# A fourth staging buffer for the weight units, other places for x and context, and another order of the beginning and of GpSimd's work, in a cross-attention and mixture-of-experts kernel

**Profiler page.** One profiled execution on the slowest core, in us unless ns is written; L12 is line 12 of the kernel. 1 busy time (PEld: TensorE's weight loads), 2 busy tenths in 40 slices (PEclk: granted clock), 3 DMA queues, 4 the chain that ended last, 5 costly groups with the idle time before them and its releaser, 6 DMA issues.

```text
span 415.7 us, 8537 instructions
## 1 busy us (share of the span) xinstructions
PE 349.7 (84%) x2598; PEld 277.7 (67%) x2598; DVE 265.3 (64%) x723; ACT 188.2 (45%) x325; POOL 132.4 (32%) x132
## 2 busy tenths in 40 slices
PE   7878789979576892278996989999999999999990
PEld 3445557646264572157883878889889889899870
DVE  4234858988838147676682788666766776677570
ACT  1457668688274562524330423334325434443420
POOL 7300030176137212530327124222223213312412
PEclk9899979999969577568998899999999999999996
DMA  7990763582435503351323244433333425324222
GB/s 252 318 308 1 238 204 103 170 289 75 131 134 157 148 0 127 127 155 26 42 63 93 25 65 66 61 44 52 40 53 53 54 48 59 45 47 64 29 28 25
DMA packets 51063, 41.80 MB, mean 101 GB/s; under 512 B 28493, under 2 KB 46478, under 8 KB 50894
## 3 DMA queue, kind: packets, MB, share of 16 engines
q1 hardware_dynamic: 40750, 27.36, 23.7%
q0 software_dynamic: 7872, 11.77, 16.0%
q10 hardware_dynamic: 2400, 2.13, 1.5%
HBM read 22.28 MB, written 13.86 MB: 87 GB/s over the span
## 4 chain that ended last, share of the span: by engine, by line
PE 55%; DVE 14%; DMA 11%; issue 6%; POOL 4%; ACT 4%; another core or an unknown queue 2%; SPq 1%; POOLq 0%; ACTq 0%; DVEq 0%
PE o_ps L778 22%; PE s_ps L760 13%; PE t_ps L760 11%; DMA wr_sb<-WrT 5%; DMA staged<-W2T 4%; DVE w1l L1076 3%; PE s_ps L645 3%; PE o_ps L664 3%; POOL rows L518 2%; PE proj L678 1%; DMA staged<-W1T 1%; DVE w2l L1076 1%; POOL rstd L490 1%; DVE negmax L1034 1%
## 5 line engine op out<-in xcount | busy, mean ns | idle before, releaser
L556 POOL DMA_INDIRECT out<-y,xm x39 | 61.1, 1567 | 135.4 <-DVE y L1302 131.1
L778 PE MATMUL o_ps<-w2l,gh 128*128 x312 | 86.0, 276 | 1.6 <-issue 1.5
L778 PE MATMUL o_ps<-w2h,gh 128*128 x312 | 86.0, 276 | 1.5 <-issue 1.5
L778 PE MATMUL o_ps<-w2h,gl 128*128 x312 | 86.1, 276 | 0.7 <-issue 0.7
L946 ACT ACTIVATE g<-s_ps,b_sb,down 128x256 f32<-128x256 f32 (+1 forms) x96 | 44.6, 526 | 84.4 <-PE s_ps L760 66.8
L1275 DVE TENSOR_SCALAR gh<-g,up 128x512 f16<-128x512 f32 x78 | 39.2, 503 | 48.5 <-ACT g L946 41.6
L946 ACT ACTIVATE g<-t_ps,b_sb,down 128x256 f32<-128x256 f32 (+1 forms) x88 | 41.7, 532 | 47.2 <-PE t_ps L760 37.1
L760 PE MATMUL s_ps<-xT,w1h 128*128 128x256 f16 (+1 forms) x384 | 52.6, 264 | 11.9 <-DVE w2l L1076 10.7
L1277 DVE SCALAR_TENSOR_TENSOR gl<-g,up,gh 128x512 f16<-128x512 f32 x78 | 58.6, 752 | 2.8
L518 POOL DMA_INDIRECT rows<-send,place x32 | 33.9, 1058 | 44.2 <-DVE place L1140 36.0
L760 PE MATMUL t_ps<-xT,w1h 128*128 128x256 f16 (+1 forms) x352 | 47.1, 258 | 0.0
(11 more groups left out here) (202 smaller groups left out, 515.6 us busy)
## 6 DMA issues: line engine op xcount, KB each, us to landing
staged<-W1T SPq DMA_DIRECT2D x8, 1024.0 KB, 6.1
staged<-W2T SPq DMA_DIRECT2D x6, 1024.0 KB, 6.0
rows<-send POOLq DMA_DIRECT2D x8, 260.0 KB, 8.0
w2l<-W2T SPq DMA_DIRECT2D x2, 1024.0 KB, 9.9
x_own<-x SPq DMA_DIRECT2D x3, 512.0 KB, 5.8
out<-x_own ACTq DMA_DIRECT2D x3, 512.0 KB
b_sb<-b SPq DMA_DIRECT2D x1, 1024.0 KB, 5.0
out<-y,xm POOLq DMA_INDIRECT x39
```

Of the source, the lines that this page charges most:

```text
L556: pool.indirect_dma_start(out=out, out_offset=bass.IndirectOffsetOnAxis(ap=xm[:, t % MB, r, META - 1:META].bitcast(I32), axis=0), in_=y2[: ...
L778: i = nc.tensor.matmul(y_ps[n % 2][:, 0:D], l[:, t % 2, m, r * P:(r + 1) * P], w[:, bass.ds(e, 1), m * D:(m + 1) * D].rearrange("p a n -> ...
```

**Starting point.**

| what | value |
|---|---|
| median of the runs | 417.97 us |
| profiled execution: own time, span | 417.42 us, 415.7 us |
| PE, DVE, ACT, POOL busy, of the span | 84%, 64%, 45%, 32% |
| first scores of sequence 0 start | 24.35 us |
| first matmul of the expert stage starts | 179.57 us |
| PE busy in 18 to 57, 57 to 93, 93 to 129, 129 to 169 us | 31.06 of 39, 32.45 of 36, 27.84 of 36, 26.11 of 40 us |
| granted clock of PE in these four | 0.92, 0.99, 0.86, 0.72 |
| DVE busy in these four | 22.19, 28.74, 25.94, 18.31 us |
| PE busy and granted clock, 200 to 416 us | 199.41 of 216 us, 0.97 |
| share of time of the DMA engines, 0 to 24 us | 0.94 |

**Computes.**

```python
# x: (4, 512, 256), ctx: (4, 512, 192)
def attention(image, text):                      # image = layernorm(x)
    query = image @ Wq + bq                      # 256 -> 256
    key   = text @ Wk + bk                       # 192 -> 256
    value = text @ Wv + bv
    weights = softmax(query @ key.T / 16)
    return weights @ value

def ffn(h):                                      # h = layernorm(x), 8 experts, top 2
    probs = softmax(h @ Wr.T)
    top_v, top_i = top_k(probs, 2); top_v /= sum(top_v)
    return sum over e of w_e * (gelu(h @ W1[e].T + b1[e]) @ W2[e].T + b2[e])   # hidden 1024

x = x + attention(layernorm(x), ctx)
x = x + ffn(layernorm(x))
```

**Modification.** There are four staging buffers for all units (and the fifth place for unit 4 alone), so unit u waits for `low` of unit 0, 1, 2, 3, 5, 6, 7, 8, 9, 10, 11 where u is 5 to 15; before it was 0 to 3 for units 4 to 7, 4 to 6 for 8 to 10, and 8 to 12 for 11 to 15. One x buffer and one context buffer move into halves of the last two experts. The router weights' wait goes from ahead of the first scores to the logits. The first value chunks go between the fold and the queries, with five matmuls on a constant tile. The order of ScalarE's squares and highs, of GpSimd's pads, roots and sends, and of VectorE's scales changes.

```diff
-RING = 3
-STAGE = [u % (RING + 1) for u in range(E)] + [(u - E) % RING for u in range(E, UNITS)]
+RING = 4
+STAGE = list(range(RING + 1)) + [(u - RING - 1) % RING for u in range(RING + 1, UNITS)]
+WARM2 = 5
...
-        ctx_sb = [w2l[:, E - 1, :]..., ctx_own]
-        x_sb = [x_own[:, 0, :, :], w2h[:, E - 2, :]..., x_own[:, 1, :, :]]
+        ctx_sb = [w[:, e, :]... for w, e in ((w1h, E - 2), (w2l, E - 1))]
+        x_sb = [x_own[:]] + [w[:, e, :]... for w, e in ((w2h, E - 2), (w1h, E - 1))]
...  SyncE
             load_unit(0)
             load_unit(1)
+            load_x(1)
             sp.dma_start(wr_sb[:], ...)
-            load_x(1)
             load_unit(2)
             load_unit(3)
             load_ctx(1)
             load_unit(4)
+            sp.wait_ge(proj_full, uses["qb", 0, 0] + 1)
             load_x(2)
-            load_unit(5)
-            load_ctx(2)
-            for u in range(6, UNITS):
-                if u == 9:
+            for u in range(5, UNITS):
+                load_unit(u)
+                if u == 6:
+                    load_ctx(2)
+                if u == 8:
                     load_x(3)
                 if u == 10:
                     load_ctx(3)
-                load_unit(u)
...  GpSimd
             rsqrt(0, 0, ln_var, ln_rstd)
-            (eight pads of the regions, one of the output)
             for b in range(B):
                 if b:
                     split_rows(b - 1)
-                if b >= 2:
-                    send_rows(b - 2, 1, range(0, 2))
                 if not last:
                     rsqrt(0, b + 1, ln_var, ln_rstd)
-                if b >= 2:
-                    send_rows(b - 2, 1, range(2, QT))
+                if not b:
+                    (eight pads of the regions, one of the output)
                 if b:
                     second_over_first(b - 1)
                     send_rows(b - 1, 0)
                 if not last:
                     rsqrt(1, b, ln2_var, ln2_rstd)
-            send_rows(B - 2, 1)
+                if b:
+                    send_rows(b - 1, 1)
...  TensorE
-            pe.wait_ge(consts, 1)
             fold()
+            values(0, range(0, 1))
+            pe.wait_ge(consts, 1)
+            keep_warm(WARM2)
             turn_x(0)
+            values(0, range(1, 3))
             queries(0)
-            values(0)
-            pe.wait_ge(wr_in, 16)
+            values(0, range(3, KT))
             for b in range(B):
                 scores(b, 0)
                 scores(b, 1)
                 if b:
+                    add_all(2 * b)
                     turn_normal(b - 1)
                 turn_probs(b, 0)
-                add_all(2 * b)
+                if not b:
+                    add_all(0)
...  ScalarE, b > 0: square(u + 2) and high(u), high(u + 1) change places
-                square(u + 2)
+                high(u)  (b > 0) or square(2)
...
-                    high(u)
-                    high(u + 1)
+                    square(u + 2)
+                high(u + 1)
                 soft(b, 3)
...
                 take_turned(b, 3)
+                if last:
+                    act.wait_ge(stored, 16 * (B - 1))
+                else:
+                    square(u + 4)
+                high(u + 2)
                 if not last:
-                    square(u + 4)
-                    high(u + 2)
                     values(b + 1)
-                    high(u + 3)
-                    store(b)
+                high(u + 3)
+                store(b)
+                if not last:
                     square(u + 5)
...  VectorE
             ln1_moments(0)
+            ln1_apply(0)
             query_bias()
-            ln1_apply(0)
...
                 residual(b, 2)
-                if not last:
-                    scale(2 * b + 1)
+                scale(2 * b + 1)
...
-            scale(E - 1)
+            early_table()
             aggregate(1, B - 1, stats2_ready, ln2_var)
-            early_table()
             low(UNITS - 2)
             low(UNITS - 1)
```

More of the change, by code:

```diff
@@ L109, in steps @@
         return [(name, b, k) for k in range(count)]
-    order = steps("a", 0, DC) + steps("qb", 0, 1) + steps("xt", 0, DC)
-    order += steps("q", 0, DC) + steps("v", 0, KT)
+    values = steps("v", 0, KT)
+    order = steps("a", 0, DC) + steps("qb", 0, 1) + values[0:1] + steps("xt", 0, DC)
+    order += values[1:3] + steps("q", 0, DC) + values[3:4]
     for b in range(B):
+        order += steps("sum", 2 * b, 1)
         if b:
             order += steps("x2t", b - 1, DC)
-        order += steps("sum", 2 * b, 1)
         if b:
@@ L204, in build @@
         wr_sb = sb("wr_sb", [P, DC, E])
-        x_own = sb("x_own", [P, XBUF - 1, QT, D])
+        x_own = sb("x_own", [P, QT, D])
         xn2 = sb("xn2", [P, QT, D])
@@ L231, in build @@
         staged = sa("staged", [P, RING, DC * M])
-        ctx_own = sa("ctx_own", [P, 2, LK])
         qT = sa("qT", [P, DC, LQ])
@@ L242, in build @@
         rowinv = sa("rowinv", [P, NT])
-        ctx_sb = [w2l[:, E - 1, :].bitcast(F32).rearrange("p (c n) -> p c n", c=2), ctx_own]
-        x_sb = [x_own[:, 0, :, :], w2h[:, E - 2, :].bitcast(F32).rearrange("p (q d) -> p q d", q=QT), x_own[:, 1, :, :]]
+        ctx_sb = [w[:, e, :].bitcast(F32).rearrange("p (c n) -> p c n", c=2) for w, e in ((w1h, E - 2), (w2l, E - 1))]
+        x_sb = [x_own[:]] + [w[:, e, :].bitcast(F32).rearrange("p (q d) -> p q d", q=QT) for w, e in ((w2h, E - 2), (w1h, E - 1))]
         stages = [staged[:, k, :] for k in range(RING)]
@@ L522, in _ @@
             rsqrt(0, 0, ln_var, ln_rstd)
[L523 to L528, removed]
             for b in range(B):
@@ L533, in _ @@
                     split_rows(b - 1)
-                if b >= 2:
-                    send_rows(b - 2, 1, range(0, 2))
                 if not last:
                     rsqrt(0, b + 1, ln_var, ln_rstd)
-                if b >= 2:
-                    send_rows(b - 2, 1, range(2, QT))
+                if not b:
+                    pool.wait_ge(prep, 5)
+                    for e in range(E):
+                        pool.dma_start(rows[e * REGION:e * REGION + TR, :].rearrange("(h p) d -> p h d", p=P),
+                                       send[0][:, 0:2, :]).then_inc(pads_set, 16)
+                    pool.dma_start(out[N:N + TR, :].rearrange("(h p) d -> p h d", p=P),
+                                   send[0][:, 0:2, 0:D]).then_inc(spare_set, 16)
                 if b:
@@ L604, in fold, with values @@
                 i.then_inc(proj_full, 1)
-            def values(b):
+            def values(b, chunks=range(KT)):
                 pe.wait_ge(ctx_in[b % 2], 32 * (b // 2 + 1))
-                for k in range(KT):
+                for k in chunks:
                     bank = begin(("v", b, k))
@@ L672, in logits @@
             def logits(b):
+                pe.wait_ge(wr_in, 16)
                 bank = begin(("logits", b, 0))
@@ L703, in add_all, with keep_warm @@
                                  start=True, stop=True).then_inc(proj_full, 1)
-            pe.wait_ge(consts, 1)
+            def keep_warm(n):
+                for k in range(n):
+                    nc.tensor.matmul(o_ps[0][:], busy[:, 0:P], busy[:], start=True, stop=True)
             fold()
[L707 to L710, removed]
             pe.wait_ge(wv_in, 32)
             pe.wait_ge(ones_row, 2)
-            values(0)
-            pe.wait_ge(wr_in, 16)
+            values(0, range(0, 1))
+            pe.wait_ge(consts, 1)
+            keep_warm(WARM2)
+            turn_x(0)
+            values(0, range(1, 3))
+            pe.wait_ge(qb_ready, 1)
+            queries(0)
+            values(0, range(3, KT))
             pe.wait_ge(b1q_ready, 1)
-            pe.wait_ge(qb_ready, 1)
             for b in range(B):
@@ L886, in _ @@
             square(0)
-            square(1)
             for b in range(B):
@@ L891, in _ @@
                 soft(b, 0)
+                if not b:
+                    square(1)
                 soft(b, 1)
@@ L895, in _ @@
                 take_turned(b, 0)
-                square(u + 2)
+                if b:
+                    high(u)
+                else:
+                    square(2)
                 if b:
@@ L901, in _ @@
                 if b:
-                    high(u)
-                    high(u + 1)
-                else:
-                    square(u + 3)
+                    square(u + 2)
+                else:
+                    high(0)
+                high(u + 1)
                 soft(b, 3)
@@ L909, in _ @@
                 take_turned(b, 2)
[L910 to L914, removed]
+                square(u + 3)
                 if not last:
@@ L917, in _ @@
                 take_turned(b, 3)
+                if last:
+                    act.wait_ge(stored, 16 * (B - 1))
+                else:
+                    square(u + 4)
+                high(u + 2)
                 if not last:
-                    square(u + 4)
-                    high(u + 2)
```

(19 more changed lines are left out.)

**Predicted.** TensorE was taken to bound most of the first stage, stopped by ScalarE's waits for late units. Gains of 12.6, 3 and 4.8 us make 20.4; less 3 returned, 17.4 us faster: 400.5 us, range 393.5 to 408.

**After the run.** Faster: a run takes 6.0% less time than it did.

The kernel after takes 393.44 us, the median of 10 runs (391.27 to 394.64); the kernel before takes 418.02 us in the same comparison. The ratio is 0.9403, 95% interval 0.9372 to 0.9434: 24.6 us faster.

The account below looks back on a forecast made before the run.

Parts of the forecast that it names:

- a unit would wait for an earlier `low`: First stage: with four staging buffers a unit waits for a `low` ten or more us earlier, more than the waits.
- the stops of 7.16 and 5.49 us would vanish: First stage: TensorE's two idle times behind late unit loads should go, with ScalarE's waits for units.
- about 12.6 us together: First stage: gain counted for the vanishing of TensorE's idle times of 7.16 and 5.49 us.
- the strongest way to a slower kernel: First stage: waits only change place, denser TensorE work lowers the later clock; 421 us; chance of over 0.2% slower 0.04.
- some 3 us: VectorE and GpSimd, busier per us once the waits are gone, give back this much of the gain.
- sequence 0 at 3 us: Load at 43.96 us, 4.88 us long, becomes unit 4's free start; 3 us counted as gain.
- the beginning at 4.8 us: Start of the kernel: first scores begin near 19.5 us instead of 24.35, 4.8 us earlier.
- moves only with the places: Path from first send to first expert matmul, 16.8 us: follows the places of sequence 2, otherwise unchanged.
- The third wait for a unit: End of the first stage: removing the last wait for a unit brings little, as sends follow sequence 2's places.
- the early last scale: End of the first stage: moving the last scale earlier brings little, as sends follow sequence 2's places.
- the same 236 us: After the start of the expert stage: time expected unchanged at 236 us.

**Why the prediction was right in its mechanism and too small in its size.**

The main cause of the 24.6 us is that the 1 MB weight units, which the first stage loads into staging buffers and turns into float16 pairs, arrive in time. With three staging buffers, ScalarE, which works in program order, waited for a unit in front of the softmax steps, TensorE stopped for 7.16 and 5.49 us, and then ran at half its clock for 5 and 13 us more. With the new staging alone, put into the kernel before, the time fell from 418.19 to 401.6 us; with the old staging put back into the kernel after, it rose from 393.44 to 412.06 us. So the staging is worth 16.6 to 18.6 us. The second cause is the beginning: with the old one put back the kernel took 397.96 us, 4.5 us more. The remaining 1.5 to 3.5 us (24.6 less 4.5 and less 18.6 or 16.6) were not tried by themselves; they are the new orders of ScalarE, GpSimd and VectorE or their interplay with the rest, and lie within the uncertainty of the 16.6.

Step by step:

- The prediction said that a unit would wait for an earlier `low` (VectorE's step that frees a staging buffer) and that the stops of 7.16 and 5.49 us would vanish. They did. ScalarE's longest wait for a unit in sequences 2 and 3 is 1.62 us after, where it was 8.84 us.
- The step that failed is the term for this, "about 12.6 us together". It was the length of the two stops and left out what TensorE does after them. Its granted clock was 0.50 from 117 to 122 us and 0.51 from 137 to 150 us, with TensorE busy in all of the 5 us and in 12.85 of the 13. At full clock that work would take about half, so the low clock cost about 9 us (an estimate: half of 18). That the clock cost time was shown on the chip: 52 constant matmuls put into the two stops of the kernel before, with no wait for a unit changed, kept the clock behind them at 1.00 and made the kernel 7.7 us faster (3 to 11 by its interval). By the Trainium skill, page "TensorE: Matmul & The Clock Gate", section "What's actually happening", the lower clock is the default and recent activity releases it; the trace agrees, since the filled stop alone made the difference between 0.51 and 1.00. The prediction had the clock only as the strongest way to a slower kernel, "TensorE's denser first stage lowers the clock granted later"; in sequences 2 and 3 it rose from 0.82 to 0.97.
- In sequences 2 and 3, up to the first send, the change itself brought 16.1 us: for the same matmuls TensorE was idle for 8.5 us less and busy for 7.6 us less. The second part is the term that was missing. It is less than the estimate of 9 us, as the clock was still 0.90 in 96 to 113 us. It is not the staging's alone either: with the new staging alone, and with the old beginning put back, TensorE's clock was low for about 4 us where sequence 2 begins (0.54 and 0.50) behind only 1.85 us of idle time, which did not happen in the kernel after. Why is open.
- The prediction gave back "some 3 us" for busier engines. Of the 12.65 us of stops 4.2 us came back as idle time of TensorE (12.65 less 8.5). There are two new stops: 3.25 us in sequence 2, behind VectorE, and 2.36 us in sequence 3, behind ScalarE, which VectorE had made late. Ahead of both stands a `low` of VectorE that took 5.85 us instead of 2.48 while GpSimd split rows. That the long `low` makes these stops is read from the trace and was not tried.
- It put sequence 0 at 3 us; it gained 2.4, and with the old staging put back it lost 4.0 again. It put the beginning at 4.8 us by a start of the scores near 19.5 us; they started at 18.43 us, 5.9 us earlier, and the old beginning in the kernel after cost 4.5 us. What share the pads, the order of TensorE's steps and the router weights have was not told apart.
- It said that the path from the first send of sequence 2 to the first expert matmul, 16.8 us, moves only with the places. It is 17.1 us after. The sends came 24.9 us earlier, and the expert stage 24.6. The third wait for a unit (7.32 us on PE) and the early last scale brought nothing of their own, as it said: with the old staging put back this wait was there again, 7.29 us, and the path was 16.0 us; in the kernel after the last `low` was done at about 149 us, 5.5 us ahead of the rows. In the traces of all six kernels the path is between 16.0 and 17.5 us.
- It said that the expert stage takes the same 236 us: 236.1 before, 236.6 after.

So the missing 7.6 us of the clock were met by an error of the other sign, 1.2 us too little given back. With 1.1 us more in the beginning and 0.5 in sequence 1, 0.6 less in sequence 0, and 0.8 lost in the path behind the first send and in the expert stage, these make 6.6 of the 7 us between 400.5 and 393.44.

**What to carry to other kernels.**

A stop of TensorE can cost more than its own length: read the granted clock of the windows behind it and add half of the time spent busy at 0.5, as an upper estimate (9 us here; filling the stops gave 7.7). Before buffers are moved, constant matmuls in a stop tell in one run what the clock behind it is worth. When a stage is relieved, name the path that binds next and measure its length, here eight sends and two transfers of 17 us, since it says which of the other repairs are worth nothing.

**What the runs showed of the hardware.**

The clock took unequal times to come back. In the kernel before it rose to 0.87 in 122 to 124 us, after some 5 us of work, but stayed at 0.50 from 139 to 148 us with TensorE busy in every microsecond, and was 0.70 in 148 to 151 us. Windows of the kernel before:

```profile
122.00:124.00 2.00, 2.00 (x9) 1.69 (x8) 1.10 (x9) 1.15 (x1) 1.27 (x2) 0.87 0.19 67
```

```profile
139.00:142.00 3.00, 3.00 (x4) 1.17 (x4) 0.67 (x6) 1.30 (x2) 0.00 (x0) 0.50 0.61 245
142.00:145.00 3.00, 3.00 (x15) 2.76 (x13) 0.76 (x2) 0.79 (x2) 0.00 (x0) 0.50 0.02 5
145.00:148.00 3.00, 3.00 (x12) 2.73 (x12) 0.00 (x0) 2.23 (x5) 0.00 (x0) 0.50 0.00 0
148.00:151.00 3.00, 3.00 (x8) 1.94 (x8) 0.88 (x2) 3.00 (x2) 0.00 (x0) 0.70 0.00 0
```

Nor does the length of a stop tell the clock behind it. Behind 1.84 us of idle time the kernel after ran eight value matmuls in 2.00 us (at 77.24 us, granted clock 1.00), and with the old beginning put back the same eight took 3.78 us behind 1.85 us (at 82.31 us, granted clock 0.50).

VectorE's `low`, which reads a float32 and a float16 tensor in SBUF, slows down beside GpSimd's copies of rows. In the timelines of DVE and POOL after, a pair of halves that takes 2.48 us alone took 5.85 us beside the 4 us of GpSimd's work:

```profile
84.86 5.85 DVE L1085 SCALAR_TENSOR_TENSOR w2l<-staged,up,w2h 128x1024 f16<-128x1024 f32 x2
...
99.71 2.48 DVE L1085 SCALAR_TENSOR_TENSOR w1l<-staged,up,w1h 128x1024 f16<-128x1024 f32 x2
```

```profile
85.50 1.05 POOL L507 CAST send<-xn 128x1024 f16<-128x1024 f32 x1
86.63 3.00 POOL L509 TENSOR_TENSOR send<-xn,send 128x1024 f16<-128x1024 f32 x1
```

It happened again at 119.09 us (5.86 us), beside the rows of the next sequence. GpSimd's subtraction took 3.00 us there, and 2.13 us in the kernel before, where the two overlapped less and `low` took 4.02 us. The Trainium skill, page "GPSIMD Engine Reference", section "1. Specifications", has GpSimd share its SBUF interfaces with VectorE, with contention for instructions that read two SBUF inputs; the trace agrees, with 5.85 against 2.48 us.
